# Recurrent stage: the halves of its first rows are made in the first convolution's program, its biases are added behind the halves of the second rows

## What was changed

The tiles of the halves of the first row group, and the semaphores that count halves, are now made ahead of both programs (`FirstRows`), at the same place in SBUF. VectorE's stream of the convolution program ends with the halves of row group 0, behind a wait for that group's output (`out_done` of iteration 0, buffer 0). VectorE's stream of the recurrent program begins with the halves of the second row group; the wait for the bias loads and their sum follow.

```diff
@@ gcn_phase, VectorE
                 both_ends(dve, NI, body)
+
+                dve.wait_ge(out_done, n(0, 0))
+                first_group = HT[:, :, 0:GROWS]
+                for k in range(KD):
+                    V.tensor_copy(first_rows.hi[:, k, :], first_group[:, k, :]).then_inc(first_rows.part, 1)
+                dve.wait_ge(first_rows.part, KD)
+                for k in range(KD):
+                    last = V.tensor_tensor(first_rows.lo[:, k, :], first_group[:, k, :], f32(first_rows.hi[:, k, :]), ALU.subtract)
+                last.then_inc(first_rows.ready, 1)
...
+class FirstRows:
+
+
+    def __init__(self, core):
+        sb = Placed(core.nc, Late.ROWS_AT)
+        self.hi, self.lo = (sb(f"b_xs{n}0", [P, KD, GROWS], F32R) for n in ("hi", "lo"))
+        self.end = sb.at
+        self.part, self.ready = core.sem("b_xs_part"), core.sem("b_xs_ready")
...
@@ lstm_phase
-        xs_part, xs_ready = core.sem("b_xs_part"), core.sem("b_xs_ready")
+        xs_part, xs_ready = rows.part, rows.ready
...
@@ lstm_phase, VectorE
-                dve.wait_ge(bias_in, 32)
-                nc.vector.tensor_tensor(bias[:, :, :], bias[:, :, :], bias2[:, :, :], ALU.add).then_inc(bias_ready, 1)
-
...
-                for b in range(2):
-                    split_x(plans[0], 0, 0, b, b)
+                split_x(plans[0], 0, 0, 1, 1)
+                dve.wait_ge(bias_in, 32)
+                nc.vector.tensor_tensor(bias[:, :, :], bias[:, :, :], bias2[:, :, :], ALU.add).then_inc(bias_ready, 1)
```

More of the change, by code:

```diff
@@ L271, in gcn_phase @@
         pS = pV[NB - 1][:, 0, :]
-        raw, first_hi, first_lo = lstm_first
+        raw, first_hi, first_lo, first_rows = lstm_first
         first_in = core.sem("a_first_in")
@@ L508, in _, with lstm_first @@
                 peeled(pe, NI, body)
-def lstm_first_weights(sb):
+class FirstRows:
[4 more added lines that the diff above has]
+        self.part, self.ready = core.sem("b_xs_part"), core.sem("b_xs_ready")
+def lstm_first(core, sb):
     shape = [P, KD, 4 * D]
-    return sb("b_raw0", shape), sb("b_whi10", shape, F32R), sb("b_wlo10", shape, F32R)
+    return sb("b_raw0", shape), sb("b_whi10", shape, F32R), sb("b_wlo10", shape, F32R), FirstRows(core)
 def lstm_phase(core, wih, whh, bih, bhh, HT, first, spill, spilled, x, tables, late):
@@ L530, in lstm_phase @@
         bias2 = sb("b_bias2", [P, SKIPS, 8])
-        early = Placed(nc, Late.ROWS_AT)
-        xs_hi, xs_lo, hs_hi, hs_lo = ([at(f"b_{n}{b}", [P, KD, GROWS], F32R) for b, at in ((0, early), (1, sb))]
-                                      for n in ("xshi", "xslo", "hshi", "hslo"))
+        rows = first[3]
+        early = Placed(nc, rows.end)
+        xs_hi, xs_lo = ([made, sb(f"b_{n}1", [P, KD, GROWS], F32R)] for made, n in ((rows.hi, "xshi"), (rows.lo, "xslo")))
+        hs_hi, hs_lo = ([at(f"b_{n}{b}", [P, KD, GROWS], F32R) for b, at in ((0, early), (1, sb))] for n in ("hshi", "hslo"))
         cell = [sb(f"b_cell{b}", [P, KD, GROWS]) for b in range(2)]
@@ L2522, in build @@
             with ExitStack() as lstm:
-                ahead = lstm_first_weights(allocator(nc, lstm)[0])
+                ahead = lstm_first(core, allocator(nc, lstm)[0])
                 gcn_phase(core, x, args["gcn_w"], args["gcn_b"], args["adj_t"], HT, args["wih"], ahead)
```

## The program it belongs to

```python
h = relu(layernorm(x))
h = relu(einsum('ts,bsh->bth', adj, h @ Wg0 + bg0))
h = relu(einsum('ts,bsh->bth', adj, h @ Wg1 + bg1))
for p in 1..4:                       # windows of p nodes
    wins = h[:, :nw * p, :].reshape(B * nw, p, H)
    # step: g = x_t @ Wih.T + h @ Whh.T + (bih + bhh); i, f, gg, o = split(g)
    #       c = sigmoid(f) * c + sigmoid(i) * tanh(gg); h = sigmoid(o) * tanh(c)
    last = lstm_last(Wih[p - 1], Whh[p - 1], bih[p - 1], bhh[p - 1], wins)
    h[:, p - 1::p, :] = last
x = x + h
...
```

## Baseline

| | |
|---|---|
| time, median of 3 runs | 2077.61 us (2077.38 to 2078.06) |
| profiled execution | 2076.97 us, its span 2075.4 us |
| TensorE matmul busy | 1971.8 us, 95% |
| VectorE busy | 1251.7 us, 60% |
| ScalarE busy | 1000.3 us, 48% |
| mean granted TensorE clock | 0.982 |

### One profiled run, no edit

One profiled execution on the slowest core, in us unless ns is written; L12 is line 12 of the kernel. 1 busy time (PEld: TensorE's weight loads), 2 busy tenths in 40 slices (PEclk: granted clock), 3 DMA queues, 4 the chain that ended last, 5 costly groups with the idle time before them and its releaser, 6 DMA issues. The chain is left out here.

```text
span 2075.4 us, 33849 instructions
## 1 busy us (share of the span) xinstructions
PE 1971.8 (95%) x12438; PEld 1633.7 (79%) x12438; DVE 1251.7 (60%) x2629; ACT 1000.3 (48%) x1675; POOL 223.8 (11%) x202
## 2 busy tenths in 40 slices
PE   6998999999999999999999789999999899898998
PEld 6997888888899999888888445757566588686898
DVE  7453665544455545655653656575665488887786
ACT  2553654333334434322332455462745246575996
POOL 1000000001111011011011161010100011100110
PEclk9999999999999999999999899999999999998999
DMA  3101001000100000101002321421414031001232
GB/s 117 52 30 41 0 0 41 0 0 0 40 1 0 0 0 0 31 1 41 41 0 81 112 82 62 134 92 60 136 32 154 6 117 63 31 0 51 77 107 92
DMA packets 81486, 99.92 MB, mean 48 GB/s; under 512 B 7408, under 2 KB 73584, under 8 KB 79088
## 3 DMA queue, kind: packets, MB, share of 16 engines
q1 hardware_dynamic: 81392, 98.65, 14.5%
HBM read 61.78 MB, written 33.55 MB: 46 GB/s over the span
## 5 line engine op out<-in xcount | busy, mean ns | idle before, releaser
L683 ACT ACTIVATE b_gate<-b_pG,b_bias 128x512 f32<-128x512 f32 (+1 forms) x504 | 304.2, 633 | 357.4 <-PE b_pG L55 356.7
L53 PE MATMUL b_pG<-b_xshi,b_whi 128*128 128x512 f32 (+1 forms) x1008 | 367.7, 365 | 6.7 <-DVE b_xslo L740 5.8
L54 PE MATMUL b_pG<-b_xslo,b_whi 128*128 128x512 f32 (+1 forms) x1008 | 366.9, 364 | 0.0
L55 PE MATMUL b_pG<-b_xshi,b_wlo 128*128 128x512 f32 (+1 forms) x1008 | 366.8, 364 | 0.0
L736 DVE CAST b_xshi<-HT 128x512 fp32r<-128x512 f32 (+3 forms) x144 | 59.6, 455 | 268.0 <-PE b_pG L55 267.9
L53 PEld LDWEIGHTS b_pG<-b_xshi,b_whi 128*128 128x128 f32 x1008 | 189.7, 188 | 34.0 <-DVE b_xslo L740 6.0
L54 PEld LDWEIGHTS b_pG<-b_xslo,b_whi 128*128 128x128 f32 x1008 | 189.8, 188 | 25.7
L55 PEld LDWEIGHTS b_pG<-b_xshi,b_wlo 128*128 128x128 f32 x1008 | 189.7, 188 | 25.6
L54 PE MATMUL b_pG<-b_hslo,b_whi 128*128 128x512 f32 (+1 forms) x576 | 205.1, 356 | 0.0
L55 PE MATMUL b_pG<-b_hshi,b_wlo 128*128 128x512 f32 (+1 forms) x576 | 205.1, 356 | 0.0
L53 PE MATMUL b_pG<-b_hshi,b_whi 128*128 128x512 f32 (+1 forms) x576 | 205.1, 356 | 0.0
(11 more groups left out here) (356 smaller groups left out, 3969.6 us busy)
## 6 DMA issues: line engine op xcount, KB each, us to landing
a_xt<-in_x SPq DMA_DIRECT2D x16, 512.0 KB, 5.5
h_scratch<-HT SPq DMA_DIRECT2D x4, 2048.0 KB, 7.6
l_x<-in_x SPq DMA_DIRECT2D x16, 512.0 KB, 3.9
l_w<-h_scratch SPq DMA_DIRECT2D x16, 512.0 KB, 5.0
x_scratch<-l_x SPq DMA_DIRECT2D x16, 512.0 KB, 3.1
c_x<-x_scratch SPq DMA_DIRECT2D x32, 256.0 KB, 3.7
x_scratch<-c_x SPq DMA_DIRECT2D x32, 256.0 KB, 2.9
l_x<-x_scratch SPq DMA_DIRECT2D x16, 512.0 KB, 3.8
```

What stands on the lines that cost most here:

```text
L53: nc.tensor.matmul(out, w_hi, x_hi, start=first, stop=False)
L54: nc.tensor.matmul(out, w_hi, x_lo, start=False, stop=False)
L55: return nc.tensor.matmul(out, w_lo, x_hi, start=False, stop=last)
L683: nc.scalar.activation(gate[s][:, g, 0:plan.n], pG[s][:, g, 0:plan.n], SIG[g], bias=bias[:, plan.p - 1, 2 * g + s:2 * g + s + 1])\
```

## Measured

New time over old: 0.9975, so close to no change.

| | before | after |
|---|---|---|
| median | 2076.93 us (20 runs) | 2070.62 us (20 runs) |
| lowest to highest | 2074.59 to 2083.95 us | 2067.64 to 2078.33 us |
| ratio, 95% interval | | 0.9975 (0.9966 to 0.9983) |
| profiled execution | 2076.97 us, span 2075.4 us | 2078.15 us, span 2076.6 us |

The changed kernel is faster by 0.25% (0.17 to 0.34%), 5.2 us by the ratio and 6.3 us by the medians. The execution that was profiled after is one of the four longest of its 20, though, and its span is longer than the one before. Two spans must not be compared here; the stretches must.

The account below looks back on a forecast made before the run. The prediction held that around the change only the hand-over between two programs bounds the kernel. An earlier start (4.2 us) plus a kept clock (2.2 us) gave 6.4 us: forecast 2071.2 us, range 2069.6 to 2073.9.

Parts of the forecast that it names:

- The start: At the hand-over, TensorE's first recurrent matmul starts as SyncE does, near 188.3 us instead of 192.50: 4.2 us gained.
- The clock: Behind the hand-over, TensorE keeps 2.4 GHz instead of the low clock over 193 to 198 us: 2.2 us gained.
- a pause of 1.6 us: TensorE's remaining pause at the hand-over, about 1.6 us, should be short enough to keep 2.4 GHz.
- later biases: Bias add near 190.5 us, three gates near 194; TensorE first needs a gate near 196.4, so no cost.
- the shift: TensorE's earlier start, 4.2 us, is kept because it runs without a gap to the end of the recurrent stage.
- The two terms: At the hand-over, 4.2 us from the earlier TensorE start plus 2.2 us from the kept clock: 6.4 us, 0.31%.

Follow-up runs that it names:

- pause filled: Kernel before with 17 added matmuls at the start of TensorE's recurrent stream, writing a bank overwritten later: 2074.03 us, ratio 0.9990.
- first halves alone: Changed kernel with the bias add put back ahead of the second row group's halves, early first halves kept: 2069.57 us, ratio 0.9968.
- biases alone: Kernel before with only the bias add moved behind both row groups' halves: 2074.04 us, ratio 0.9989.

## Afterwards

### Why the prediction was right

**The main cause.** Before, TensorE stood still for 5.83 us between the convolutions and the recurrent stage, because its first matmul waited for bias loads, the bias add and 2.05 us of halves in a row on VectorE. With the first halves made in the convolution's program, where VectorE has nothing left to do, the pause is 1.37 us. That gives 4.5 us. And the granted clock no longer falls after it (1.00 instead of 0.58 over the five microseconds from 193 us on), which gives another 2.2 us. Together they are the 6.7 us that lie between the last convolution matmul and the last recurrent one, a distance called the middle below: 946.9 us where it was 953.6. Over the whole kernel the ratio is 0.9975 (0.9966 to 0.9983), the medians are 2070.62 and 2076.93 us.

**The start was predicted at 4.2 us and is 4.5.** The prediction read it from the start of SyncE's first instruction in the new program, and allowed TensorE 0.3 us more. In the changed kernel TensorE, whose first matmul waits for nothing there, starts within 0.04 us of SyncE, so the 0.3 us are gained too.

**The clock was predicted at 2.2 us and is 2.2.** The prediction took it from the share of the clock that was missing behind the pause. With the pause of the kernel before filled with matmuls whose results are overwritten, and the path to the first real one left as it was, the clock stayed up and the middle was 951.4 us: just these 2.2 us were gained (the whole kernel: 2074.03 us, ratio 0.9990, 0.9981 to 0.9999). That a pause of 1.6 us would keep the clock was assumed without a row that shows it. It held for 1.37 us; with only the biases moved, a pause of 3.51 us still let the clock fall.

**That later biases would cost nothing held.** The bias add now comes at 190.64 us, ScalarE's first gate at 191.40, and TensorE never waits for a gate there. The other part of the change, the later bias add, does nothing that can be seen beside the first: with the biases put back ahead of the second halves the kernel took 2069.57 us, ratio 0.9968 (0.9956 to 0.9980), and the same 946.9 us in the middle. Alone, in the kernel before, the moved bias add is worth 2.9 us in the middle (the whole kernel: 2074.04 us, ratio 0.9989, 0.9980 to 0.9999), since then it takes the bias load off the path of the first halves.

**That the shift would be kept held for the recurrent stage; behind it the clock can hide it.** The prediction had TensorE run without a gap to the end of that stage; there is one, of 0.7 us, the same before and after. Behind the stage the prediction had no term, and in the profiled execution of the changed kernel 7.5 us were lost there, where edge attention begins and TensorE has pauses again: the granted clock was 0.81 over the first 100 us, against 0.90 before. The early start is neither needed nor enough for this: with the biases put back the way from the last recurrent matmul to the kernel's last products took 929.2 us, as before, while the kernel before with only the pause filled, which lacks the early start, took 933.3. In the five profiled executions this time goes with the granted clock of those first 100 us: 928.5 us at 0.91, 929.2 at 0.90 twice, 933.3 at 0.85, 936.7 at 0.81. That the lower clock is what costs the time is read from this; no run held the clock up there.

Of the 20 runs of the changed kernel the four longest (2077.74 to 2078.33 us) have a mean granted clock of 0.978, against 0.981 to 0.984 in the others; one of them is the profiled one. Of the 20 runs before, two (2083.20 and 2083.95 us) stand as far above the rest, and of another 22 one (2082.61 us, mean clock 0.975). So this loss differs from execution to execution of one kernel. Whether the change makes the long ones more frequent, 4 of 20 against 3 of 42 cannot tell, and it stays open. They may be why the ratio gives 5.2 us and not the 6.7 us of the middle, which its interval still holds: without them, a choice made after the fact, the means are 2076.7 and 2070.2 us, 6.4 us apart.

**Some of the closeness is luck.** The two terms make 6.4 us and the medians differ by 6.3, but the terms measured 6.7: the 0.3 us missing in the start term and the 0.4 us of the 6.7 that the medians do not show happen to cancel. The forecast of 2071.2 us also set out from 2077.61 us, a median of 3 runs, where 20 runs have 2076.93.

### What to carry to other kernels

At the seam of two programs, ask what the first instruction of the limiting engine waits for, and whether its inputs exist already in the program before, where some engine is idle. Price such a pause twice: the pause itself, and the stretch of low clock behind it. Shortening the pause need not save the second price: a pause of 3.51 us instead of 5.83 still cost 1.7 of 2.2 us, one of 1.37 us nothing. When the clock falls differently from execution to execution, compare distances between landmarks of the work (the starts of the same matmuls) in two traces, not their spans.

### What the runs showed of the hardware

TensorE's clock followed the pause with a delay. After a pause of 1.37 us it stayed at 2.4 GHz. With a pause of 3.51 us, from 184.74 to 188.25 us, it was granted 1.00 from 185 to 188 us and 0.57 over the four microseconds from 188 us, a loss of 1.7 us. With the pause of 5.83 us, which ended at 192.50 us, it was 1.00 to 190 us, 0.50 from 191 us and 0.58 over 193 to 198 us, a loss of about 2.2 us. So the low level mostly met work, not the pause that brought it.

The same instructions met the clock at other levels in other executions: over the 100 us behind the last recurrent matmul it was granted 0.90, 0.81, 0.90, 0.91 and 0.85, and from that matmul to the kernel's last products the profiled executions took 929.2, 936.7, 929.2, 928.5 and 933.3 us (before, after, first halves alone, biases alone, pause filled). The Trainium skill, on the page "TensorE: Matmul & The Clock Gate", Part 1, says that the interval over which the chip judges TensorE's activity is free-running and does not start anew with a kernel. These five times, which spread over 8.2 us for the same work, go with that but do not show it, since no run here sets that phase on purpose.
